# States of a selective scan taken in pairs: one scan over two rows, in place in PSUM

## The chip, the cores and the metric

The kernel runs on the 8 cores of one Trainium2 chip, each core with its own rows and no exchange between them. The metric is the device time of the slowest core in microseconds (us), the median of three runs.

## The reference, cut to what matters

The model is an S4 kernel table, a Mamba-like mixer and a gated low-rank expert layer. The change is in the mixer's recurrence:

```python
delta = jax.nn.softplus(dt @ Wdt.T + dt_bias)
def step(state, xs):
    d_t, B_t, C_t, u_t = xs
    dA = jnp.exp(d_t[..., None] * A)
    state = dA * state + (d_t * u_t)[..., None] * B_t[:, None, :]
    y_t = jnp.einsum('bdn,bn->bd', state, C_t)
    return (state, y_t)
y = jnp.swapaxes(ys, 0, 1) + u * D_param
y = y * jax.nn.silu(gate)
return y @ W_out.T
```

There are 2048 channels and 16 states for each channel.

## The kernel before, in words

Each core owns 320 output tokens (FULL) and 320 tokens ahead of them (WARM). The channels lie on the partitions, in 16 chunks of 128. `scan_part` walks over the chunks c (0 to 15) and in each over the states n (0 to 15): 256 steps k. `front_part` before it makes the inputs, `output_part` after it the rest of the layer.

Of the 320 warm tokens only their sum into the first state of the full tokens is wanted, and the decay from each warm token to the end of the warm part is one exponential of a reversed running sum. So a step does this:

- ScalarE, `factors(k)`: L805 writes `warm_decay` (one PSUM bank) once VectorE has used the last one, L807 writes `full_decay` (two banks in turn).
- GpSimd, L870: `drive` = (step size times u) times B, for two steps at a time (1280 elements per partition: per step 320 warm and 320 full), into a ring of 6 steps.
- VectorE, `warm(k)`, L896: warm decay times warm drive, summed into `s0` (a DVE_READ_ACCUMULATOR record follows it). `scan(k)`, L903: the scan over 320 full tokens, from `full_decay` in PSUM and `drive` in SBUF into `state` in PSUM. `product(k)`, L909: state times C into a ring of 4 buffers `prod`, which lie in `s4T`, `w_place` and `prod`.
- TensorE, L1005: an identity matmul adds the product into `y_ps`.

VectorE's order is written out by hand: scan(k), warm(k+1), product(k). Once a chunk come `spans(c + 1)` after scan n = 10 (L882 finishes the step sizes of the next chunk, L887 is the reversed running sum), `gate(c)` after product n = 15 (L914) and `finish(c - 1)` after product n = 0 (L920). ScalarE works one step ahead, and fills in eight pieces of the next chunk's step sizes (L772 to L783), a diagonal (L799), three pieces of the gate (L789 to L795) and the copies of output units (L821). GpSimd's order in a chunk is: the drives for n = 0, 2, ... 12, then `steps_times_u(c + 1)` (L856), which needs L882 of the next chunk, then the drive for n = 14. A drive waits until the ring's place is free: the drive of step pair g waits for the scans of pair g - 3. TensorE has beside the sums eight gate matmuls a chunk (L958), two for step sizes (L951) and the output units (L982).

The two orders that meet, GpSimd's and VectorE's:

```python
many = 1 if k < 2 else 2
if many == 2 and n % 2:
    continue
need(pool, scan_ok, k + many - RING_U)
pool.tensor_tensor(drive[...], ...).then_inc(drive_ok, many)
if n == SPANS_AT + 2 and c + 1 < DC:
    steps_times_u(c + 1)
```

Of the kernel before, what the change touches and what calls it, by code (L numbers as in the profile page):

```python
# [33 lines left out]
N = 16  # L34
# [611 lines left out]
def scan_part(nc, a, sem, keep):  # L646
# [4 lines left out]
    with ExitStack() as ctx:  # L651
# [7 lines left out]
        RING_U, RING_C = 6, 4  # L659

        span = sb("span", [P, 2, WARM + WARM + FULL])
        rest, warm_step, step = slice(0, WARM), slice(WARM, 2 * WARM), slice(2 * WARM, 2 * WARM + FULL)
        both_steps = slice(WARM, WARM + TOK)
        sp_tmp = sb("sp_tmp", [P, TOK])
        du = sb("du", [P, 2, TOK])
        drive = sb("drive", [P, RING_U, TOK])
        s0 = sb("s0", [P, N])
# [5 lines left out]
        junk, g_sig = s4_room[:, 0:WARM], s4_room[:, WARM:WARM + FULL]  # L673

        own_prod = sb("prod", [P, RING_C - 2, FULL])
        prod = [s4_room[:, WARM + FULL:WARM + 2 * FULL], keep["w_place"][:, W_PLACE - FULL:]] + [own_prod[:, x] for x in range(RING_C - 2)]
# [80 lines left out]
        def _(act):  # L757
            one = keep["one"]

            def step_sizes(part, half, c):  # L760


                x, to = (0, step) if half == FULL_SLOTS else (1, warm_step)
                t = sp_tmp[:, to.start - both_steps.start:to.stop - both_steps.start]
                if part == "x":
                    act.wait_ge(dl_mm, 2 * c + x + 1)
                    if half == FULL_SLOTS:
                        need(act, r_ok, c - 1)
# [31 lines left out]

            def factors(k):
                c = k // N
                act.wait_ge(r_ok, c + 1)
                need(act, warm_ok, k)
                act.activation(warm_decay, span[:, c % 2, rest], ACT.Exp, scale=a_par[:, k:k + 1]).then_inc(wexp_ok, 1)  # L805
                need(act, scan_ok, k - 1)
                act.activation(full_decay[k % 2], span[:, c % 2, step], ACT.Exp, scale=a_par[:, k:k + 1]).then_inc(fexp_ok, 1)  # L807
# [15 lines left out]
            act.wait_ge(sc_set, 2)  # L823
# [4 lines left out]
            factors(0)  # L828
            for c in range(DC):
                for n in range(N):  # L830
                    k = N * c + n
                    if k + 1 < STEPS:
                        factors(k + 1)
# [18 lines left out]
        def _(pool):  # L852
# [5 lines left out]
            for c in range(DC):  # L858
                for n in range(N):
                    k = N * c + n  # L860
                    if n == 0:
                        pool.wait_ge(du_ok, c + 1)
                    if c == 0 and n in BC_FROM:
                        pool.wait_ge(keep["bc_ld"][BC_FROM.index(n)], 2 * DMA)

                    many = 1 if k < 2 else 2
                    if many == 2 and n % 2:
                        continue
                    need(pool, scan_ok, k + many - RING_U)
                    pool.tensor_tensor(drive[:, k % RING_U:k % RING_U + many], du[:, c % 2].unsqueeze(1).broadcast_to([P, many, TOK]),  # L870
                                       b_bc[:, n:n + many], ALU.mult).then_inc(drive_ok, many)
                    if n == SPANS_AT + 2 and c + 1 < DC:
                        steps_times_u(c + 1)

        @block.vector
        def _(dve):
            def spans(c):
# [9 lines left out]
                dve.tensor_tensor_scan(span[:, c % 2, WARM - 2::-1], ones[:, 0:WARM - 1],  # L887
                                       span[:, c % 2, 2 * WARM - 1:WARM:-1], 0.0, ALU.mult, ALU.add).then_inc(r_ok, 1)

            def warm(k):  # L890

                dve.wait_ge(wexp_ok, k + 1)
                dve.wait_ge(drive_ok, k + 1)
                need(dve, scan_ok, k - N + 1)
                need(dve, warm_ok, k)
                dve.scalar_tensor_tensor(out=junk, in0=warm_decay, scalar=1.0, in1=drive[:, k % RING_U, 0:WARM],  # L896
                                         op0=ALU.mult, op1=ALU.mult, accum_out=s0[:, k % N:k % N + 1]).then_inc(warm_ok, 1)

            def scan(k):
                dve.wait_ge(warm_ok, k + 1)  # L900
                dve.wait_ge(fexp_ok, k + 1)
                need(dve, prod_ok, k - 1)
                dve.tensor_tensor_scan(state[k % 2], full_decay[k % 2], drive[:, k % RING_U, WARM:], s0[:, k % N:k % N + 1],  # L903
                                       ALU.mult, ALU.add).then_inc(scan_ok, 1)

            def product(k):
                dve.wait_ge(scan_ok, k + 1)
                need(dve, sum_ok, k - RING_C + 1)
                dve.tensor_tensor(prod[k % RING_C], state[k % 2], c_bc[:, k % N], ALU.mult).then_inc(prod_ok, 1)  # L909
# [12 lines left out]
            dve.memset(span[:, 0, WARM - 1:WARM], 0.0).then_inc(sc_set, 1)  # L922
            dve.memset(span[:, 1, WARM - 1:WARM], 0.0).then_inc(sc_set, 1)
            dve.wait_ge(sc_set, 2)
            spans(0)
            warm(0)
            for c in range(DC):
                for n in range(N):
                    k = N * c + n
                    scan(k)  # L930
                    if n == SPANS_AT and c + 1 < DC:
                        spans(c + 1)
                    if k + 1 < STEPS:
                        warm(k + 1)
                    product(k)
                    if n == GATE_AT:
                        gate(c)
                    if n == 0 and c:
                        finish(c - 1)
# [3 lines left out]
        def _(pe):  # L943
# [46 lines left out]
            for c in range(DC):  # L990
                for n in range(N):
# [12 lines left out]
                    pe.wait_ge(prod_ok, k + 1)  # L1004
                    pe.matmul(y_ps, ident[:], prod[k % RING_C], start=False, stop=(n == N - 1)).then_inc(sum_ok, 1)  # L1005
# [401 lines left out]
```

## Time and profile before

| what | us |
|---|---|
| median of 3 runs | 783.66 |
| lowest, highest | 778.9, 788.71 |
| span of the profiled execution (slowest core, core 6) | 775.2 |
| shortest span of a core | 762.7 |
| what lies around the span, by the median | 8.5 |

The span goes from the first to the last instruction of a core. For the profiled execution no time of its own is given beside its span, so the median less the span, 783.66 - 775.2 = 8.5, stands for what lies around it. The three runs differ by 9.8 from end to end.

### The profile page before, as it was taken

To read this page: it belongs to the slowest core of one execution; us is meant where nothing else is said; L and a number is where in the kernel's file an instruction comes from. 1 tells how busy PE (TensorE), PEld (TensorE's weight loads), DVE (VectorE), ACT (ScalarE), POOL (GpSimd) and SP (SyncE) were. 2 spreads that over 40 slices of the span, in tenths; PEclk is the share of its full clock that TensorE was granted. 3 is DMA by queue.
4 is the path that set the end of the run, shared out by engine and by line. 5 is a ranking of instruction groups with operands and counts; after the bars stand their busy time and mean duration, and the time that the engine had idled before them with its cause. 6 is when DMAs were issued, how large, how long until landed. Compare 5 with 4: busy or idle time off the path is not lost. (4 is left out here: it accounts for less than half of the span.)

```text
span 775.2 us, 8871 instructions; the slowest of 8 cores (762.7 to 775.2 us)
## 1 busy us (share of the span) xinstructions
PE 624.1 (81%) x2206; PEld 323.3 (42%) x2206; DVE 671.7 (87%) x1433; ACT 426.1 (55%) x904; POOL 490.4 (63%) x232
## 2 busy tenths in 40 slices
PE   4979875998953477977878988887988898888897
PEld 3634342557821233433434434443443443443443
DVE  6999695999933499999999999999999999996632
ACT  2423000466643357767867777787787787762100
POOL 0401946235514498988998898898898889891100
PEclk9989988899975679689979999999999999998999
DMA  8212221227339810600000002020010200004401
GB/s 257 72 54 82 81 55 55 58 66 226 114 26 221 211 39 8 239 30 29 0 30 30 0 30 83 1 84 29 23 62 28 86 1 28 1 1 133 155 28 41
DMA packets 21139, 54.18 MB, mean 70 GB/s; under 512 B 4992, under 2 KB 8448, under 8 KB 20448
## 3 DMA queue, kind: packets, MB, share of 16 engines
q1 hardware_dynamic: 20368, 51.05, 22.5%
q10 hardware_dynamic: 720, 2.57, 1.2%
q8 instruction: 17, 0.28, 0.2%
q14 instruction: 34, 0.28, 0.1%
HBM read 51.70 MB, written 1.92 MB: 69 GB/s over the span
## 5 line engine op out<-in xcount | busy, mean ns | idle before, releaser
L870 POOL TENSOR_TENSOR drive<-du,raw_bc 128x1280 f32<-128x1280 f32 (+1 forms) x129 | 367.9, 2878 | 44.5 <-DMA c_bc<-bc_scr 21.8
L903 DVE TENSOR_TENSOR_SCAN state<-full_decay,s,drive 128x320 f32<-128x320 f32 x256 | 225.1, 879 | 0.0
L805 ACT ACTIVATE warm_decay<-span,a_par 128x320 f32<-128x320 f32 x256 | 135.7, 530 | 135.1 <-DVE s4T L896 128.5
L1005 PE MATMUL y_ps<-prod,ident 128*128 128x320 f32 x256 | 109.7, 516 | 56.2 <-DVE prod L909 56.0
L896 DVE SCALAR_TENSOR_TENSOR s4T<-warm_decay,drive 128x320 f32<-128x320 f32 x256 | 120.5, 471 | 26.6 <-issue 17.5
L807 ACT ACTIVATE full_decay<-span,a_par 128x320 f32<-128x320 f32 x256 | 131.2, 513 | 0.0
L581 PE MATMUL u_ps<-xnT,w_place 128*128 128x512 f32 (+1 forms) x304 | 116.5, 546 | 4.5 <-ACT raw_bc L249 4.5
L1005 PEld LDWEIGHTS y_ps<-prod,ident 128*128 128x128 f32 x256 | 44.1, 205 | 124.4 <-DVE prod L909 113.1
L958 PE MATMUL dt_ps<-xnT,w_g_sb 128*128 128x320 f32 x256 | 94.4, 452 | 0.0
L581 PEld LDWEIGHTS u_ps<-xnT,w_place 128*128 128x128 f32 x304 | 55.3, 201 | 63.7 <-issue 58.3
L982 PE MATMUL unit_ps<-w_place,u_all 128*128 128x512 f32 (+1 forms) x156 | 67.8, 605 | 0.8 <-DVE u_all L920 0.8
L401 POOL TENSOR_TENSOR u_all<-u_all,w_place 128x378 f32<-128x378 f32 (+1 forms) x32 | 36.7, 1167 | 49.5 <-ACT w_place L297 49.5
L1005 PE MATMUL y_ps<-s4T,ident 128*128 128x320 f32 x128 | 53.5, 503 | 17.3 <-DVE s4T L909 17.1
L1005 PE MATMUL y_ps<-w_place,ident 128*128 128x320 f32 x128 | 52.8, 496 | 17.9 <-DVE w_place L909 17.7
L909 DVE TENSOR_TENSOR prod<-state,c_bc 128x320 f32<-128x320 f32 x128 | 61.8, 483 | 0.0
L958 PEld LDWEIGHTS dt_ps<-xnT,w_g_sb 128*128 128x128 f32 x256 | 51.1, 200 | 22.3 <-issue 3.3
L856 POOL TENSOR_TENSOR du<-span,u_all 128x640 f32<-128x640 f32 x15 | 31.6, 2108 | 36.4 <-DVE span L882 36.4
L540 DVE SCALAR_TENSOR_TENSOR u_all<-raw_bc,conv_w,u_all 128x378 f32<-128x378 f32 (+1 forms) x96 | 53.9, 625 | 0.0
L1005 PEld LDWEIGHTS y_ps<-s4T,ident 128*128 128x128 f32 x128 | 24.2, 211 | 46.4 <-DVE s4T L909 39.6
L1005 PEld LDWEIGHTS y_ps<-w_place,ident 128*128 128x128 f32 x128 | 22.7, 204 | 49.7 <-DVE w_place L909 43.7
L249 ACT COPY raw_bc<-u_ps 128x512 f32<-128x512 f32 x16 | 9.2, 584 | 55.7 <-PE u_ps L581 55.7
L375 POOL TENSOR_TENSOR u_all<-t_swp,t_hsg 128x2048 f32<-128x2048 f32 x1 | 7.9, 7884 | 48.0 <-DVE t_hsg L493 48.0
(231 smaller groups left out, 847.3 us busy)
## 6 DMA issues: line engine op xcount, KB each, us to landing
w_place<-in_w_u SPq DMA_DIRECT2D x32, 512.0 KB, 4.0
w_g_sb<-in_w_g SPq DMA_DIRECT2D x16, 512.0 KB, 3.4
w_place<-in_w_out SPq DMA_DIRECT2D x4, 1024.0 KB, 5.2
raw_bc<-bc_scr SPq DMA_DIRECT2D x2, 1280.0 KB, 23.7
w_place<-in_w_out SPq DMA_DIRECT2D x2, 1280.0 KB, 12.4
w_place<-in_rows ACTq DMA_DIRECT2D x4, 512.0 KB, 6.8
w_a_sb<-in_w_a SPq DMA_DIRECT2D x1, 2048.0 KB, 13.6
w_b_sb<-in_w_b SPq DMA_DIRECT2D x1, 2048.0 KB, 18.3
```

The costliest lines, as they stand in the source:

```text
L401: pool.tensor_tensor(u, u, packed(sig[kind][c % 2]), ALU.mult).then_inc(u_act[kind], 1)
L540: dve.scalar_tensor_tensor(out=u, in0=r, scalar=tap, in1=u, op0=ALU.mult, op1=ALU.add).then_inc(counter, 1)
L581: last = pe.matmul(out, w_u[:, j % RING_W, m, :], columns[:, m, :], start=(m == 0), stop=(m == KC - 1))
L805: act.activation(warm_decay, span[:, c % 2, rest], ACT.Exp, scale=a_par[:, k:k + 1]).then_inc(wexp_ok, 1)
L807: act.activation(full_decay[k % 2], span[:, c % 2, step], ACT.Exp, scale=a_par[:, k:k + 1]).then_inc(fexp_ok, 1)
L870: pool.tensor_tensor(drive[:, k % RING_U:k % RING_U + many], du[:, c % 2].unsqueeze(1).broadcast_to([P, many, TOK]), b_bc[:, n:n + many], ...
L896: dve.scalar_tensor_tensor(out=junk, in0=warm_decay, scalar=1.0, in1=drive[:, k % RING_U, 0:WARM], op0=ALU.mult, op1=ALU.mult, accum_out=s ...
L903: dve.tensor_tensor_scan(state[k % 2], full_decay[k % 2], drive[:, k % RING_U, WARM:], s0[:, k % N:k % N + 1], ALU.mult, ALU.add).then_inc ...
L909: dve.tensor_tensor(prod[k % RING_C], state[k % 2], c_bc[:, k % N], ALU.mult).then_inc(prod_ok, 1)
L958: mm = pe.matmul(g_ps, w_g[:, c % 2, m, :], xnT[:, m, WARM - HS:WARM - HS + FULL], start=(m == 0), stop=(m == KC - 1))
L982: mm = pe.matmul(unit_ps[to], u_all[:, c, WARM + P * i:WARM + P * i + n], w_out[half][:, c - GROUPS[g][0], :], start=(g == 0 and c == GROU ...
L1005: pe.matmul(y_ps, ident[:], prod[k % RING_C], start=False, stop=(n == N - 1)).then_inc(sum_ok, 1)
```

## The change

- Two states of a chunk, a pair, are scanned by one instruction over 642 elements: in each row of 321 the first element is a zero decay with the first state as its drive, so the scan starts anew there. It works in place: decay and state are one block in PSUM (five banks for two pairs and their warm decays). ScalarE writes the two zeros (`cut`).
- One activation for each step makes full and warm decay together (2 x 320); `span` is laid out as warm steps, full steps, reversed sums for that.
- One product for each pair (2 x 320), into a ring of 2 pairs; TensorE still adds each half by itself.
- `warm` stays one for each step and writes its sum into the drive's first element. Both warms of a pair now wait for both activations of the pair, and the second activation waits for the second warm of the pair before.
- `drive` has the same ring of 3 pairs, in rows of 321. GpSimd's order stays.
- VectorE: scan(pair g), at n = 0 `finish`, at n = 10 `spans`, then the first warm of pair g + 1, the product of g, at the end of a chunk the gate, then the second warm of pair g + 1.

```diff
-        RING_U, RING_C = 6, 4
+        RING_U, RING_C = 3, 2
+        PAIR, SEG = 2, FULL + 1
+        BLOCK = PAIR * SEG
+        decay = ps("decay", [P, 5 * BANK])
+        place = lambda g: 3 * BANK * (g % 2)
+        warm_at = lambda k: place(k // PAIR) + BLOCK if k % PAIR == 0 else 2 * BANK
+        full_at = lambda k: place(k // PAIR) + SEG * (k % PAIR) + 1
...
+            def cut(g):
+                need(act, prod_ok, g - 1)
+                act.copy(by_state(g)[:, :, 0:1], zeros[:].unsqueeze(2)).then_inc(zero_ok, 1)
             def factors(k):
                 act.wait_ge(r_ok, c + 1)
-                need(act, warm_ok, k)
-                act.activation(warm_decay, span[:, c % 2, rest], ...)
-                need(act, scan_ok, k - 1)
-                act.activation(full_decay[k % 2], span[:, c % 2, step], ...)
+                if k % PAIR:
+                    need(act, warm_ok, k - 1)
+                act.activation(both_decays(k), two(span[:, c % 2, step.start:rest.stop]), ...).then_inc(exp_ok, 1)
...
-                    need(pool, scan_ok, k + many - RING_U)
+                    need(pool, scan_ok, k // PAIR - RING_U + 1)
...
             def warm(k):
-                dve.wait_ge(wexp_ok, k + 1)
+                dve.wait_ge(exp_ok, k + PAIR - k % PAIR)
                 dve.wait_ge(drive_ok, k + 1)
+            def scan(g):
+                dve.wait_ge(zero_ok, g + 1)
+                dve.wait_ge(warm_ok, PAIR * (g + 1))
+                dve.tensor_tensor_scan(pair_decay(g), pair_decay(g), full_drive(g), 0.0, ALU.mult, ALU.add).then_inc(scan_ok, 1)
+            def product(g):
+                n = PAIR * g % N
+                dve.wait_ge(scan_ok, g + 1)
+                need(dve, sum_ok, PAIR * (g - RING_C + 1))
+                dve.tensor_tensor(prod[g % RING_C], by_state(g)[:, :, 1:], c_bc[:, n:n + PAIR], ALU.mult).then_inc(prod_ok, 1)
```

What stands on VectorE around `spans` in a middle chunk before (the scan printed as SCALAR_TENSOR_TENSOR with `state` as its output, warm with `s4T,s0`, product with `prod` or its other buffers; first row scan n = 10):

```order
L903 SCALAR_TENSOR_TENSOR state0<-full_decay0,s0,drive 128x320 [waits prod_ok,fexp_ok,warm_ok]
L882 SCALAR_TENSOR_TENSOR span<-span,sp_tmp 128x640 [waits dl_act_warm,dl_act_full]
L887 SCALAR_TENSOR_TENSOR span<-ones,span 128x319 [waits dl_add]
L896 SCALAR_TENSOR_TENSOR s4T,s0<-warm_decay,drive 128x320 [waits scan_ok,warm_ok,drive_ok,wexp_ok]
L909 TENSOR_TENSOR prod<-state0,c_bc 128x320 [waits sum_ok,scan_ok]
L903 SCALAR_TENSOR_TENSOR state1<-full_decay1,s0,drive 128x320 [waits prod_ok,fexp_ok,warm_ok]
L896 SCALAR_TENSOR_TENSOR s4T,s0<-warm_decay,drive 128x320 [waits scan_ok,warm_ok,drive_ok,wexp_ok]
L909 TENSOR_TENSOR prod<-state1,c_bc 128x320 [waits sum_ok,scan_ok]
```

After these rows come scan 12, warm 13, product 12, scan 13 and then warm 14. The same place after the change, first row the scan of n = 10 and 11, last row the first warm of the pair n = 14, 15:

```order
L926 SCALAR_TENSOR_TENSOR decay<-decay,drive 128x642 [waits warm_ok,zero_ok]
L907 SCALAR_TENSOR_TENSOR span<-span,sp_tmp 128x640 [waits dl_act_warm,dl_act_full]
L912 SCALAR_TENSOR_TENSOR span<-ones,span 128x319 [waits dl_add]
L920 SCALAR_TENSOR_TENSOR w_place,drive<-decay,drive 128x320 [waits warm_ok,drive_ok,exp_ok]
L932 TENSOR_TENSOR prod<-decay,c_bc 128x640 [waits sum_ok,scan_ok]
L920 SCALAR_TENSOR_TENSOR w_place,drive<-decay,drive 128x320 [waits warm_ok,drive_ok,exp_ok]
L926 SCALAR_TENSOR_TENSOR decay<-decay,drive 128x642 [waits warm_ok,zero_ok]
L920 SCALAR_TENSOR_TENSOR w_place,drive<-decay,drive 128x320 [waits warm_ok,drive_ok,exp_ok]
```

`spans` stood ahead of three scans of one row up to warm 14; now it stands ahead of one scan of two rows. A scan now comes straight behind the warm that it waits for.

ScalarE around one step before, and around one pair after:

```order
L805 ACTIVATE warm_decay<-span,a_par 128x320 [waits warm_ok,r_ok]
L807 ACTIVATE full_decay<-span,a_par 128x320 [waits scan_ok]
L777 ACTIVATE sp_tmp<-span 128x320 [waits dl_add,dl_cp]
L805 ACTIVATE warm_decay<-span,a_par 128x320 [waits warm_ok,r_ok]
L807 ACTIVATE full_decay<-span,a_par 128x320 [waits scan_ok]
```

The same after the change, with the small copy of zeros ahead of the two wide activations:

```order
L819 COPY decay<-zeros 128x2 [waits prod_ok]
L826 ACTIVATE decay<-span,a_par 128x2x320 [waits r_ok]
L826 ACTIVATE decay<-span,a_par 128x2x320 [waits warm_ok,r_ok]
L793 ACTIVATE sp_tmp<-span 128x320 [waits dl_add,dl_cp]
L788 ACTIVATE span<-dt_ps,dt_bias 128x320 [waits dl_mm]
```

The side pieces, which stood one behind each step's two activations, now stand together behind a pair's.

## Rows read from the trace of the kernel before

**Rows 1.** The page: busy time by engine, then the granted clock in 40 slices.
```profile
PE 624.1 (81%) x2206; PEld 323.3 (42%) x2206; DVE 671.7 (87%) x1433; ACT 426.1 (55%) x904; POOL 490.4 (63%) x232
PEclk9989988899975679689979999999999999998999
```

**Rows 2.** Windows: busy time of each engine, granted clock, DMA share, GB/s.
```profile
340.00:380.00 40.00, 31.90 (x77) 15.77 (x78) 39.76 (x99) 29.61 (x64) 36.89 (x14) 0.83 0.04 15
460.00:500.00 40.00, 36.72 (x112) 17.81 (x112) 39.97 (x99) 32.22 (x69) 35.30 (x13) 1.00 0.11 41
```

**Rows 3.** Groups by line: busy, mean ns, idle before and its releasers.
```profile
L903 DVE TENSOR_TENSOR_SCAN state<-full_decay,s,drive 128x320 f32<-128x320 f32 x256 | 225.1, 879 | 0.0
...
L805 ACT ACTIVATE warm_decay<-span,a_par 128x320 f32<-128x320 f32 x256 | 135.7, 530 | 135.1 <-DVE s4T L896 128.5 <-DVE span L887 2.3
```

**Rows 4.** Timeline of VectorE around `spans` in a middle chunk: start, length, what.
```profile
443.13 0.48 DVE L909 TENSOR_TENSOR w_place<-state,c_bc 128x320 f32<-128x320 f32 x1
443.53 0.88 DVE L903 TENSOR_TENSOR_SCAN state<-full_decay,s,drive 128x320 f32<-128x320 f32 x1
444.32 0.80 DVE L882 SCALAR_TENSOR_TENSOR span<-span,sp_tmp 128x640 f32<-128x640 f32 x1
445.15 0.82 DVE L887 TENSOR_TENSOR_SCAN span<-ones,span 128x319 f32<-128x319 f32 x1
445.89 0.47 DVE L896 SCALAR_TENSOR_TENSOR s4T<-warm_decay,drive 128x320 f32<-128x320 f32 x1
446.28 0.08 DVE L896 DVE_READ_ACCUMULATOR s4T<-warm_decay,drive 128x1 f32 x1
446.28 0.49 DVE L909 TENSOR_TENSOR prod<-state,c_bc 128x320 f32<-128x320 f32 x1
...
450.66 0.47 DVE L896 SCALAR_TENSOR_TENSOR s4T<-warm_decay,drive 128x320 f32<-128x320 f32 x1
```

**Rows 5.** Timeline of VectorE at the first steps.
```profile
228.98 0.82 DVE L886 TENSOR_TENSOR du<-span,u_all 128x640 f32<-128x640 f32 x1
235.44 0.49 DVE L896 SCALAR_TENSOR_TENSOR s4T<-warm_decay,drive 128x320 f32<-128x320 f32 x1 [4.89 <-POOL drive L870]
235.85 0.08 DVE L896 DVE_READ_ACCUMULATOR s4T<-warm_decay,drive 128x1 f32 x1
235.97 0.89 DVE L903 TENSOR_TENSOR_SCAN state<-full_decay,s,drive 128x320 f32<-128x320 f32 x1
```

**Rows 6.** Timeline of VectorE at the last step.
```profile
702.68 0.88 DVE L903 TENSOR_TENSOR_SCAN state<-full_decay,s,drive 128x320 f32<-128x320 f32 x1
703.59 0.49 DVE L909 TENSOR_TENSOR prod<-state,c_bc 128x320 f32<-128x320 f32 x1
705.61 0.49 DVE L920 TENSOR_TENSOR u_all<-y_ps,s_gate 128x320 f32<-128x320 f32 x1 [1.13 <-PE y_ps L1005]
```

**Rows 7.** Timeline of GpSimd around the same `spans`.
```profile
439.77 2.91 POOL L870 TENSOR_TENSOR drive<-du,raw_bc 128x1280 f32<-128x1280 f32 x1 [0.27 <-DVE state L903]
445.20 2.11 POOL L856 TENSOR_TENSOR du<-span,u_all 128x640 f32<-128x640 f32 x1 [2.52 <-DVE span L882]
447.27 11.48 POOL L870 TENSOR_TENSOR drive<-du,raw_bc 128x1280 f32<-128x1280 f32 x4
```

**Rows 8.** One line of the kernel, L856: lengths min/median/max in ns, first and last start.
```profile
L856 POOL TENSOR_TENSOR du<-span,u_all x15: 2102/2108/2117, 276.1 to 668.6; 128x640 f32<-128x640 f32 x15
```

**Rows 9.** Timeline of ScalarE behind the same `spans`.
```profile
446.46 0.53 ACT L805 ACTIVATE warm_decay<-span,a_par 128x320 f32<-128x320 f32 x1 [2.19 <-DVE s4T L896]
446.93 0.51 ACT L807 ACTIVATE full_decay<-span,a_par 128x320 f32<-128x320 f32 x1
```

**Rows 10.** Groups of ScalarE by form: three widths of a copy.
```profile
L821 ACT COPY u_all<-unit_ps 128x512 f32<-128x512 f32 x14 | 7.9, 568 | 0.0
...
L1079 ACT COPY o_xnT<-o_ps 128x1024 f32<-128x1024 f32 x2 | 2.0, 1012 | 7.3 <-PE o_ps L1238 7.3
...
L240 ACT ACTIVATE mv<-mv 128x1 f32<-128x1 f32 x5 | 1.0, 203 | 0.2
```

More of the change, by code:

```diff
@@ L657, in scan_part @@
         s4T, w_out, w_last, partial = keep["s4T"], keep["w_out"], keep["w_last"], keep["partial"]
-        RING_U, RING_C = 6, 4
-        span = sb("span", [P, 2, WARM + WARM + FULL])
-        rest, warm_step, step = slice(0, WARM), slice(WARM, 2 * WARM), slice(2 * WARM, 2 * WARM + FULL)
-        both_steps = slice(WARM, WARM + TOK)
+        RING_U, RING_C = 3, 2
+        PAIR, SEG = 2, FULL + 1
+        BLOCK = PAIR * SEG
+        BANK = 512
+        span = sb("span", [P, 2, WARM + FULL + WARM])
+        warm_step, step, rest = slice(0, WARM), slice(WARM, WARM + FULL), slice(WARM + FULL, WARM + FULL + WARM)
+        both_steps = slice(0, TOK)
         sp_tmp = sb("sp_tmp", [P, TOK])
         du = sb("du", [P, 2, TOK])
-        drive = sb("drive", [P, RING_U, TOK])
-        s0 = sb("s0", [P, N])
+        drive = sb("drive", [P, RING_U, 2 * BLOCK])
+        zeros = sb("zeros", [P, PAIR])
         s_gate = sb("s_gate", [P, FULL])
@@ L803, in factors, with pair_factors @@
                 act.wait_ge(r_ok, c + 1)
-                need(act, warm_ok, k)
-                act.activation(warm_decay, span[:, c % 2, rest], ACT.Exp, scale=a_par[:, k:k + 1]).then_inc(wexp_ok, 1)
-                need(act, scan_ok, k - 1)
-                act.activation(full_decay[k % 2], span[:, c % 2, step], ACT.Exp, scale=a_par[:, k:k + 1]).then_inc(fexp_ok, 1)
+                if k % PAIR:
+                    need(act, warm_ok, k - 1)
+                act.activation(both_decays(k), two(span[:, c % 2, step.start:rest.stop]), ACT.Exp, scale=a_par[:, k:k + 1]).then_inc(exp_ok, 1)
+            def pair_factors(g):
+                cut(g)
+                for m in range(PAIR):
+                    factors(PAIR * g + m)
             def unit_out(j):
@@ L831, in _ @@
                     k = N * c + n
-                    if k + 1 < STEPS:
-                        factors(k + 1)
+                    if n % PAIR == 0 and k + PAIR < STEPS:
+                        pair_factors(k // PAIR + 1)
                     if c + 1 < DC:
@@ L886, in spans @@
                     dve.tensor_tensor(du[:, 0], steps, u_all[:, 0], ALU.mult).then_inc(du_ok, 1)
-                dve.tensor_tensor_scan(span[:, c % 2, WARM - 2::-1], ones[:, 0:WARM - 1],
-                                       span[:, c % 2, 2 * WARM - 1:WARM:-1], 0.0, ALU.mult, ALU.add).then_inc(r_ok, 1)
+                dve.tensor_tensor_scan(span[:, c % 2, rest.stop - 2:rest.start - 1:-1], ones[:, 0:WARM - 1],
+                                       span[:, c % 2, warm_step.stop - 1:warm_step.start:-1], 0.0, ALU.mult, ALU.add).then_inc(r_ok, 1)
@@ L899, in scan @@
[L899 to L909, printed above, removed]
+                dve.scalar_tensor_tensor(out=junk, in0=decay[:, warm_at(k):warm_at(k) + WARM], scalar=1.0, in1=warm_drive(k),
+                                         op0=ALU.mult, op1=ALU.mult, accum_out=first_state(k)).then_inc(warm_ok, 1)
@@ L920, in finish @@
                 dve.tensor_tensor(u_all[:, c, WARM:], y_ps, s_gate[:], ALU.mult).then_inc(y_ok, 1)
-            dve.memset(span[:, 0, WARM - 1:WARM], 0.0).then_inc(sc_set, 1)
-            dve.memset(span[:, 1, WARM - 1:WARM], 0.0).then_inc(sc_set, 1)
-            dve.wait_ge(sc_set, 2)
+            for x in range(2):
+                dve.memset(span[:, x, rest.stop - 1:rest.stop], 0.0).then_inc(sc_set, 1)
+            dve.memset(zeros[:], 0.0).then_inc(sc_set, 1)
+            dve.wait_ge(sc_set, 3)
             spans(0)
-            warm(0)
+            for k in range(PAIR):
+                warm(k)
             for c in range(DC):
-                for n in range(N):
+                for n in range(0, N, PAIR):
                     k = N * c + n
-                    scan(k)
+                    g = k // PAIR
+                    scan(g)
+                    if n == 0 and c:
+                        finish(c - 1)
                     if n == SPANS_AT and c + 1 < DC:
                         spans(c + 1)
[L933 to L936, printed above, removed]
+                    if k + PAIR < STEPS:
+                        warm(k + PAIR)
+                    product(g)
+                    if n == N - PAIR:
                         gate(c)
-                    if n == 0 and c:
-                        finish(c - 1)
+                    if k + PAIR < STEPS:
+                        warm(k + PAIR + 1)
             finish(DC - 1)
@@ L1003, in _ @@
                         pe.matmul(y_ps, d_diag[:, c % 2], u_all[:, c, WARM:], start=True, stop=False)
[L1004 to L1005 removed]
+                    pe.wait_ge(prod_ok, k // PAIR + 1)
+                    pe.matmul(y_ps, ident[:], prod[(k // PAIR) % RING_C][:, k % PAIR], start=False, stop=(n == N - 1)).then_inc(sum_ok, 1)
                     if n == N - 1 and c + 2 < DC:
```

36 lines of the change are left out of this document (19 added, 17 removed).

## The prediction

> **What bounds the kernel now.** I read the page first, then the windows, the groups by line, and the timelines of VectorE, GpSimd and ScalarE at one place, around `spans` in a middle chunk. The page shows VectorE busiest (87%), TensorE next (81%) [rows 1]. The windows say where: in the stretch of the steps VectorE is busy 39.76 of 40 us and 39.97 of 40 us, TensorE 31.90 and 36.72 [rows 2]. So VectorE sets the time of the 256 steps, and a busy engine of which nothing waits must be made to do less. The granted clock is 0.83 in the first of these windows and 1.00 in the second, and VectorE is as full in both: TensorE's level (2.4 GHz, or 1.2 GHz for a part of the window) decides nothing here. ScalarE idles 135.1 us ahead of L805, nearly all of it for VectorE [rows 3]: it has room, by its sum.
>
> GpSimd is the one to look at closely. A drive for two steps takes 2.91 us [rows 7], two steps on VectorE (450.66 - 445.89) / 3 x 2 = 3.18 us [rows 4]. In a chunk it needs 8 x 2.87 (11.48 / 4, start to start) + 2.07 for `du` = 25.0 us of a chunk of (668.6 - 276.1) / 14 = 28.04 us [rows 7, 8]. Its 3 us of slack lie all at one place: it sits 2.52 us until L882 [rows 7], and then has `du` and the drive of n = 14, 15 to make. That drive starts at 447.27 and ends at 450.17; warm 14 takes it at 450.66 [rows 4, 7]. With 0.08 us from one engine to the next (445.12, the end of L882, to 445.20) the margin is 0.4 us.
>
> **The change on VectorE, step by step.** A following instruction that waits for nothing starts about 0.08 us before the end of the record ahead of it: product to scan 0.40 for 0.48, scan to L882 0.79 for 0.88, warm to product 0.39 for 0.47 [rows 4].
>
> The scan over 642. No row has a scan of that width. Below: L887 scans 319 elements in SBUF in 0.82 us, and a plain product of 640 elements in SBUF takes 0.82 too [rows 4, 5]. A plain one goes from 0.48 us at 320 to 0.82 at 640, 1.05 ns an element and 0.15 fixed; so a scan costs as much per element as two plain ones, 2.08 ns, and the same 0.15; L903 with its output in PSUM has 0.06 more. 642 elements then take 0.879 + 322 x 0.00208 = 1.55 us, 1.46 start to start. Above: all of it by the element, 2 x 0.879 = 1.76, 1.67 start to start. I take 1.46, as the two 0.82 agree so well. In place in one PSUM block is in no row; a reason for a gain I don't see, a loss is a rival below.
>
> The Trainium skill (DVE: opcode table, instruction layouts, handler registers and perf-mode slots, section Datapath and trigger behaviour) says that the built-in tensor_tensor_scan runs at half throughput. By that rule the lower value holds at any width; the row shows it at one width only.
>
> The product over 640: 0.48 + 0.33 = 0.82, 0.74 start to start, against 2 x 0.40. The two warms stay, 0.39 each where what follows doesn't wait for them. But the second warm now stands straight ahead of the scan that waits for its sum. This stands once in the trace, at the first step: the warm starts at 235.44, its accumulator record ends at 235.93, the scan starts at 235.97 [rows 5]. That is 0.53 in place of 0.39, 0.13 more with rounding. The last scan and its product show the same kind of step, 0.91 in place of 0.79 [rows 6], and L882 to L887 0.83 for a record of 0.80 [rows 4].
>
> A pair: 1.46 + 0.39 + 0.74 + 0.53 = 3.12 us in place of 3.18. 128 pairs: -7.7 us. Most of what the wide scan and product save (0.12 + 0.06) goes back in that one dependence. `spans`, gate and finish cost what they cost.
>
> The Trainium skill (VectorE: DVE Perf Modes, section The DRAIN you can't avoid) reports that a semaphore after each of 8 copies cost nothing against one after the last. By that rule the warm would pass on in 0.39 and a pair take 2.99. The rows above show 0.91 against 0.79 for a scan, so I go by the rows.
>
> **GpSimd at `spans`.** Let L882 end at 445.12, as in the rows. `du` starts at 445.20, the drive of n = 14, 15 at 447.27, its end is 450.17, VectorE can have it at 450.25: nothing of this is touched (same elements, rows of 320 in place of 1280; I take 2.90 for it). VectorE meanwhile: L887 445.15, warm 12 445.89, product 446.28, warm 13 447.02, scan 447.55, and warm 14 would start at 449.01, not at 450.66, since one scan of two rows stands between where three single steps stood. It waits 450.25 - 449.01 = 1.24 us. That is in 15 chunks, the last has no `spans`: +18.6 us. What is queued behind warm 14 on VectorE is all of the rest, so the wait is on the path in full. Afterwards GpSimd makes 2.87 against 3.12 and gets ahead again.
>
> **ScalarE.** Its chain in a pair: the copy of zeros waits for the product of the pair before; then two activations; then both warms of the next pair. The end of the product is 0. Copy starts at 0.09 (446.36 to 446.46 [rows 4, 9]), 0.15 long (0.203 [rows 10] less the overlap). An activation of 640: copies from 512 to 1024 grow 0.444 us, 0.87 ns an element [rows 10]; 0.51 + 0.28 = 0.79, start to start 0.46 + 0.28 = 0.74 [rows 9]. So 0.24, 0.98, end 1.77, VectorE has it at 1.85. VectorE needs it when the scan lets the next warm go: -0.08 + 0.53 + 1.46 = 1.91. It is hidden by 0.06 us only. Its side pieces have from 1.77 to 3.21, 1.4 us, for at most two of 0.45 and now and then a unit copy: they fit, or miss by 0.1. I cost ScalarE at nothing; the bound above is with both widths by the element (2 x 0.53 = 1.06), in the rivals. ScalarE's total, some 2.6 of 3.12 us, fits too.
>
> **TensorE** adds two halves behind each product instead of one. `finish` waited 1.13 us at the very end already [rows 6]; a longer product and one more sum behind it add about 0.8. Inside, `finish` has the gate, a warm and a scan (2.4 us) for two sums. At the start, the first scan needs two drives instead of one, but the stretch waits for GpSimd and DMAs either way: nothing.
>
> **Sum.** -7.7 + 18.6 + 0.8 = +11.7. Span 775.2 + 11.7 = 786.9; with 8.5 around it, 795.4. The median shown was 783.7: 1.5% slower. Within 2% is what a measurement of this kernel can tell from no change, so I call it the same: 795.
>
> **The rivals.**
>
> Cheaper than thought (1): the wait at warm 14 doesn't come, since GpSimd is faster than its rows, or warm to scan costs 0.39. Without the wait: 795 - 18.6 = 776. Without the dependence: 128 x 0.13 = 16.6 less, but warm 14 is early by 0.13 more in 15 chunks, 1.9 back: 780. For it: one row only for the dependence. Against: the rows of GpSimd are very even (2102 to 2117 ns [rows 8]). Chance 0.13.
>
> The scan's fixed part is large (2): if it took one plain clock an element (1.05 ns), 642 would take 0.88 + 0.34 = 1.22, 0.34 less a pair: -43, and warm 14 waits 0.34 more in 15 chunks, +5: 757. Against: the agreement of the two 0.82. Chance 0.07.
>
> ScalarE's chain takes the place of the scan as what lets the warm go (3): its place is the first warm of a pair, it decides from 0.06 us on, and each 0.01 beyond costs 1.1 us (128 pairs less the 15 at which VectorE waits for GpSimd anyhow). With 1.06 for each activation: 0.24 + 0.98 + 1.06 + 0.08 = 2.36, 0.45 over, x 113 = +51: 846. With 0.1 more for each activation, 0.14 over: +16: 811. For it: it is the tightest place, an activation over two parts in different banks is in no row. Against: widths grow gently in all rows of ScalarE. This is the case on the slow side, taken at 0.14, with the chance below. Chance 0.13.
>
> The scan costs by the element, or in place in PSUM costs that much (4): +0.21 a pair, +26.9, and the wait at warm 14 shrinks by 0.21 x 15 = 3.2: +24: 819. Chance 0.12.
>
> That the change doesn't do what it says: the number of scans and products can't be other than 128 by the order; no chance left for it.
>
> **How the numbers follow.** Forecast 795, chance 0.55, its own range 787 to 804. Faster by over 2% (under 768) is rival 2 and a rest of rival 1: 0.09. Slower by over 2% (over 799.3) are rivals 3 and 4, 0.25 less a little, and a fifth of the forecast's own: 0.35. The rest, 0.56, is within 2%. The range reaches down to rival 1 (776) and up to rival 4 (819); rival 2 and the far part of rival 3 are left out.
>
> **What would show it.** Scan records 128 x 1.55 us, products 0.82; from the start of a pair's second warm to the scan 0.53; 15 waits of VectorE for GpSimd's drive, near 1.2 us each, all at n = 14; a chunk of 28.7 to 28.8 us in place of 28.04; next to no wait of a warm for the activations, whose records are near 0.79. I am wrong if the scan's length is off by over 0.1, if the warms wait for ScalarE in most pairs, or if the 15 waits are missing.

## The result, and the profile after

The changed kernel took 808.54 us (median of 6 runs, 797.69 to 811.88) beside 785.1 us for the kernel before (6 runs): ratio 1.0221, 95% interval 1.014 to 1.0301. Run again later beside the kernel before on one chip it was 798.85 against 777.17: 1.0275, 1.0249 to 1.0302. So it is slower by 2 to 3%, 22 us in the second comparison. Forecast were 795, and 11.7 us more than before. (Four of the six runs of the first comparison were in a slower state of the chip; they lift that median and stay out of the ratio.)

The page of the changed kernel: span 795.9 (775.2 before), VectorE less busy than before in us and in share [rows 1].

```profile
span 795.9 us, 7866 instructions; the slowest of 8 cores (783.6 to 795.9 us)
PE 613.6 (77%) x2206; PEld 328.1 (41%) x2206; DVE 656.2 (82%) x1178; ACT 385.3 (48%) x776; POOL 489.1 (61%) x232
```

Where VectorE was busy 39.8 and 40.0 of 40 us [rows 2], the windows now show 35.0 and 34.5:

```profile
340.00:380.00 40.00, 26.30 (x65) 13.72 (x66) 35.01 (x69) 22.14 (x45) 34.48 (x14) 0.80 0.10 28
460.00:500.00 40.00, 32.34 (x97) 14.14 (x96) 34.54 (x67) 24.46 (x49) 34.06 (x13) 0.96 0.16 55
```

So the change did cut VectorE's work, and gave it waits. The groups of the lines that answer to [rows 3] (mean ns of one behind the busy time, then idle time before them):

```profile
L826 ACT ACTIVATE decay<-span,a_par 128x640 f32<-128x640 f32 x256 | 194.7, 790 | 10.2 <-DVE w_place L920 7.9 <-DVE span L912 2.2
L926 DVE TENSOR_TENSOR_SCAN decay<-decay,drive 128x642 f32<-128x642 f32 x128 | 192.3, 1503 | 13.6 <-DVE w_place L920 0.5
L920 DVE SCALAR_TENSOR_TENSOR w_place<-decay,drive 128x320 f32<-128x320 f32 x256 | 122.6, 479 | 48.2 <-POOL drive L894 41.0 <-ACT decay L826 7.2
```

The timeline of VectorE around `spans` (L907, L912), the place of [rows 4]:

```profile
454.69 1.50 DVE L926 TENSOR_TENSOR_SCAN decay<-decay,drive 128x642 f32<-128x642 f32 x1
456.10 0.81 DVE L907 SCALAR_TENSOR_TENSOR span<-span,sp_tmp 128x640 f32<-128x640 f32 x1
456.94 0.82 DVE L912 TENSOR_TENSOR_SCAN span<-ones,span 128x319 f32<-128x319 f32 x1
457.68 0.47 DVE L920 SCALAR_TENSOR_TENSOR w_place<-decay,drive 128x320 f32<-128x320 f32 x1
...
458.07 0.82 DVE L932 TENSOR_TENSOR prod<-decay,c_bc 128x640 f32<-128x640 f32 x1
458.81 0.48 DVE L920 SCALAR_TENSOR_TENSOR w_place<-decay,drive 128x320 f32<-128x320 f32 x1
...
459.40 1.50 DVE L926 TENSOR_TENSOR_SCAN decay<-decay,drive 128x642 f32<-128x642 f32 x1
462.05 0.49 DVE L920 SCALAR_TENSOR_TENSOR w_place<-decay,drive 128x320 f32<-128x320 f32 x1 [1.15 <-POOL drive L894]
```

The scan is 1.50 us long, 1.41 start to start; the product 0.82 and 0.74; a pair's first warm to the product 0.39; its second warm to the scan 0.59 (458.81 to 459.40). The pair is 1.41 + 0.39 + 0.74 + 0.59 = 3.13 or 3.14 us, against 3.18 before. The last row is warm 14, for which VectorE idles 1.15 us until GpSimd's drive is there. Start to start the loss is 1.24 us, since a warm that waits for nothing starts 1.41 behind the scan (459.40 + 1.41 = 460.81), and this one starts at 462.05. GpSimd's timeline answers to [rows 7]: `du` starts at 456.99, the drive of n = 14, 15 at 459.06.

```profile
456.99 2.11 POOL L880 TENSOR_TENSOR du<-span,u_all 128x640 f32<-128x640 f32 x1 [4.03 <-DVE span L907]
459.06 11.46 POOL L894 TENSOR_TENSOR drive<-du,raw_bc 128x1280 f32<-128x1280 f32 x4
```

An idle time of 1.14 or 1.15 us stands there in each of the 15 chunks. The starts of L907 give the length of a chunk, first of an early, then of a late one:

```profile
365.59 0.81 DVE L907 SCALAR_TENSOR_TENSOR span<-span,sp_tmp 128x640 f32<-128x640 f32 x1
396.21 0.81 DVE L907 SCALAR_TENSOR_TENSOR span<-span,sp_tmp 128x640 f32<-128x640 f32 x1
...
631.23 0.81 DVE L907 SCALAR_TENSOR_TENSOR span<-span,sp_tmp 128x640 f32<-128x640 f32 x1
659.96 0.81 DVE L907 SCALAR_TENSOR_TENSOR span<-span,sp_tmp 128x640 f32<-128x640 f32 x1
```

The late one is 28.73 us, against 27.83 in the trace of before (the mean of 28.04 in [rows 8] holds some longer early chunks). (From here on, the early chunks are 1 to 5, the late ones 8 to 14.) The early one is 30.62. There ScalarE waits for TensorE, and VectorE behind it for an activation. ScalarE's timeline in that chunk:

```profile
384.72 0.53 ACT L788 ACTIVATE span<-dt_ps,dt_bias 128x320 f32<-128x320 f32 x1 [2.43 <-PE dt_ps L979]
385.14 0.17 ACT L819 COPY decay<-zeros 128x2 f32<-128x2 f32 x1
385.23 1.52 ACT L826 ACTIVATE decay<-span,a_par 128x640 f32<-128x640 f32 x2
```

and VectorE's at the same time:

```profile
383.79 1.50 DVE L926 TENSOR_TENSOR_SCAN decay<-decay,drive 128x642 f32<-128x642 f32 x1
386.78 0.49 DVE L920 SCALAR_TENSOR_TENSOR w_place<-decay,drive 128x320 f32<-128x320 f32 x1 [1.49 <-ACT decay L826]
```

L788 is a side piece, the step sizes of the next chunk. The activations behind it follow it without a gap, and the warm at 386.78 starts right behind their end (386.75). TensorE was at its lower level there. In the windows the granted clock is the figure behind the five busy times, and VectorE is the third of these:

```profile
371.00:376.00 5.00, 1.38 (x5) 0.71 (x5) 4.36 (x10) 2.07 (x5) 5.00 (x3) 0.83 0.25 97
376.00:381.00 5.00, 5.00 (x9) 2.49 (x10) 4.61 (x11) 2.74 (x6) 5.00 (x3) 0.50 0.00 0
381.00:386.00 5.00, 5.00 (x12) 2.56 (x11) 4.18 (x7) 2.57 (x7) 5.00 (x3) 0.65 0.00 0
```

Before its fall to 0.50 (1.2 GHz) TensorE had been busy 1.38 of 5 us. The kernel before had such stretches too, and its VectorE stayed full in them:

```profile
401.00:406.00 5.00, 5.00 (x10) 2.49 (x10) 5.00 (x13) 2.95 (x7) 5.00 (x3) 0.50 0.00 0
```

One more wait is new inside the chunks: `finish` (L943) waits for TensorE's last sums, 0.18 us in five early chunks and 1.80 in chunk 7, where the granted clock is 0.66 (466 to 471 us). It got no experiment of its own.

```profile
470.64 0.49 DVE L943 TENSOR_TENSOR u_all<-y_ps,s_gate 128x320 f32<-128x320 f32 x1 [1.80 <-PE y_ps L1033]
```

That gives three theories of the loss, each with an edit: GpSimd's order, the dependence of the scan on the warm ahead of it, and the late side piece.

### The profile page after: what moved, and what is told of

Its sections match the earlier page's. It is cut to its first block and busy times, and to the rows that moved or that the text cites. A ratio compares the mean times of both kernels' runs of the same rounds, so it can differ in the third digit from the quotient of the medians.

```text
span 795.9 us, 7866 instructions; the slowest of 8 cores (783.6 to 795.9 us)
## 1 busy us (share of the span) xinstructions
PE 613.6 (77%) x2206; PEld 328.1 (41%) x2206; DVE 656.2 (82%) x1178; ACT 385.3 (48%) x776; POOL 489.1 (61%) x232
## 5 line engine op out<-in xcount | busy, mean ns | idle before, releaser
L926 DVE TENSOR_TENSOR_SCAN decay<-decay,drive 128x642 f32<-128x642 f32 x128 | 192.3, 1503 | 13.6 <-DVE w_place L920 0.5
L826 ACT ACTIVATE decay<-span,a_par 128x640 f32<-128x640 f32 x256 | 194.7, 790 | 10.2 <-DVE w_place L920 7.9
L920 DVE SCALAR_TENSOR_TENSOR w_place<-decay,drive 128x320 f32<-128x320 f32 x256 | 122.6, 479 | 48.2 <-POOL drive L894 41.0
L1033 PE MATMUL y_ps<-prod,ident 128*128 128x320 f32 x256 | 103.7, 506 | 61.6 <-DVE prod L932 61.5
L1033 PE MATMUL y_ps<-s4T,ident 128*128 128x320 f32 x256 | 100.8, 494 | 63.5 <-DVE s4T L932 63.4
L1033 PEld LDWEIGHTS y_ps<-s4T,ident 128*128 128x128 f32 x256 | 48.1, 206 | 118.7 <-DVE s4T L932 97.9
L819 ACT COPY decay<-zeros 128x2 f32<-128x2 f32 x128 | 21.1, 165 | 152.5 <-DVE prod L932 86.9
L932 DVE TENSOR_TENSOR prod<-decay,c_bc 128x640 f32<-128x640 f32 x64 | 52.5, 820 | 0.0
L932 DVE TENSOR_TENSOR s4T<-decay,c_bc 128x640 f32<-128x640 f32 x64 | 52.4, 819 | 0.0
L788 ACT ACTIVATE span<-dt_ps,dt_bias 128x320 f32<-128x320 f32 x31 | 16.4, 529 | 41.5 <-PE dt_ps L979 40.9
```

Of the source, the lines that this page charges most:

```text
L826: act.activation(both_decays(k), two(span[:, c % 2, step.start:rest.stop]), ACT.Exp, scale=a_par[:, k:k + 1]).then_inc(exp_ok, 1)
L920: dve.scalar_tensor_tensor(out=junk, in0=decay[:, warm_at(k):warm_at(k) + WARM], scalar=1.0, in1=warm_drive(k), op0=ALU.mult, op1=ALU.mult ...
L926: dve.tensor_tensor_scan(pair_decay(g), pair_decay(g), full_drive(g), 0.0, ALU.mult, ALU.add).then_inc(scan_ok, 1)
L932: dve.tensor_tensor(prod[g % RING_C], by_state(g)[:, :, 1:], c_bc[:, n:n + PAIR], ALU.mult).then_inc(prod_ok, 1)
L1033: pe.matmul(y_ps, ident[:], prod[(k // PAIR) % RING_C][:, k % PAIR], start=False, stop=(n == N - 1)).then_inc(sum_ok, 1)
```

## The experiments

Each experiment was measured beside the kernel before, and its ratio is to that one. The changed kernel's own ratio is 1.0275 (experiment 8), so what an edit of it gains is read from the difference to 1.0275.

**1. `du` behind the drive of n = 14.**

```diff
-                    if n == SPANS_AT + 2 and c + 1 < DC:
+                    if n == N - 2 and c + 1 < DC:
                         steps_times_u(c + 1)
```

> The changed kernel with one order altered on GpSimd: du of the next chunk is made behind the drive of n = 14, 15, not ahead of it. Theory A (VectorE's 15 waits of 1.15 us at n = 14 are GpSimd's du standing ahead of that drive): the 15 waits go, a chunk falls from 28.73 to about 27.6 us, the span by 15 x 1.15 = 17 us, to about 779. Rival B (GpSimd as a whole is too slow, the wait only shows there): the waits move to the first warm of the next chunk and the chunk stays near 28.7. Either way GpSimd's own records stay at 2.90 and 2.11 us.

Measured: 780.19 against 778.59, ratio 1.0014 (0.9988 to 1.0041); span 780.6. The 15 waits are gone, GpSimd's records are as long as before, and a late chunk takes 27.47 us:

```profile
620.39 0.81 DVE L907 SCALAR_TENSOR_TENSOR span<-span,sp_tmp 128x640 f32<-128x640 f32 x1
647.87 0.81 DVE L907 SCALAR_TENSOR_TENSOR span<-span,sp_tmp 128x640 f32<-128x640 f32 x1
```

Theory A holds: a late chunk is 1.26 us shorter, and the ratio falls by 0.026, some 20 us. GpSimd's total was not the matter, its order was. With this one edit a late chunk is shorter than before the change (27.83), yet the time is no better: chunk 1 takes 32.0 us, chunks 2 to 5 28.5 to 29.4, chunk 7 30.9.

**2. Two scans of 321 in place of one of 642.**

```diff
-                dve.wait_ge(warm_ok, PAIR * (g + 1))
-                dve.tensor_tensor_scan(pair_decay(g), pair_decay(g), full_drive(g), 0.0, ALU.mult, ALU.add).then_inc(scan_ok, 1)
+                for m in range(PAIR):
+                    row = slice(SEG * m, SEG * m + SEG)
+                    dve.wait_ge(warm_ok, PAIR * g + m + 1)
+                    ins = dve.tensor_tensor_scan(pair_decay(g)[:, row], pair_decay(g)[:, row], full_drive(g)[:, row], 0.0, ALU.mult, ALU.add)
+                ins.then_inc(scan_ok, 1)
```

> The changed kernel with the scan over 642 taken apart into two in-place scans over 321, the second of which waits for the second warm; the rest as it is. Theory A (the merged scan saves one fixed part, about 0.08 us start to start, but stands straight behind the warm that it waits for, 0.59 us from that warm's start in place of 0.40): each scan of 321 takes about 0.83 us, 0.75 start to start; the warm-to-scan step falls to 0.40; a pair goes from 3.14 to about 3.03 us, and the span gets some 12 us shorter (128 x 0.11 less 15 x 0.11), near 784. Rival B (the wait costs nothing, the merged scan is what saves): warm to scan stays at 0.59 and the span gets 128 x 0.08 = 10 us longer, near 806.

Measured: 789.59 against 778.59, ratio 1.0132 (1.0092 to 1.0172); span 784.5. The timeline of its VectorE:

```profile
443.79 0.48 DVE L920 SCALAR_TENSOR_TENSOR w_place<-decay,drive 128x320 f32<-128x320 f32 x1
...
444.19 0.82 DVE L935 TENSOR_TENSOR prod<-decay,c_bc 128x640 f32<-128x640 f32 x1
444.93 0.48 DVE L920 SCALAR_TENSOR_TENSOR w_place<-decay,drive 128x320 f32<-128x320 f32 x1
...
445.33 1.55 DVE L928 TENSOR_TENSOR_SCAN decay<-decay,drive 128x321 f32<-128x321 f32 x2
446.79 0.48 DVE L920 SCALAR_TENSOR_TENSOR w_place<-decay,drive 128x320 f32<-128x320 f32 x1
```

The two scans take 1.46 us start to start where one took 1.41; warm to scan falls from 0.59 to 0.40. A pair is 3.00 us (443.79 to 446.79), 0.14 less. Theory A holds: merging the scans saves 0.05 us a pair and costs 0.19. The ratio falls by 0.014, some 11 us, of the 128 x 0.14 = 18; VectorE's idle time at warm 14 grows to 1.29 us each, and its waits for activations grow from 7.2 to 8.3 us in all.

**3. ScalarE's warm pieces one step later.**

```diff
-                            for half, order in ((FULL_SLOTS, (1, 2, 5, 7)), (WARM_SLOTS, (3, 4, 6, 8))):
+                            for half, order in ((FULL_SLOTS, (1, 2, 5, 7)), (WARM_SLOTS, (4, 5, 6, 8))):
```

> The changed kernel with two of ScalarE's side pieces one step later: the warm half's first piece from n = 3 to n = 4 and its second from n = 4 to n = 5, so that they stand behind the next pair's two activations. Theory A (in chunks 1 to 6, where TensorE is at its lower level, that piece waits for its product and holds back the activations behind it): VectorE's waits for an activation (7.2 us in 7 places) go, chunks 1 to 5 fall from 30.3 to 30.6 us to about 28.9, the span gets 7 to 9 us shorter, near 788. Rival B (TensorE itself is late there, and passes its delay on by the sums): the waits turn into waits for sums and the span stays within 3 us.

Measured: 791.78, ratio 1.0165 (1.0112 to 1.0219). VectorE waits for no activation in its trace, and an early chunk takes 29.02 us:

```profile
363.31 0.81 DVE L907 SCALAR_TENSOR_TENSOR span<-span,sp_tmp 128x640 f32<-128x640 f32 x1
392.33 0.81 DVE L907 SCALAR_TENSOR_TENSOR span<-span,sp_tmp 128x640 f32<-128x640 f32 x1
```

Theory A holds, and the ratio falls by 0.011, some 9 us. TensorE's windows there still show 0.50 and 0.59, so the level fell as before, and in the early chunks it hurt almost only through the side piece (`finish` still waits 0.18 us). In chunk 7 the edit gains nothing: `finish` waits 2.39 us for TensorE's sums, at a granted clock of 0.51 (461 to 466 us), and the chunk takes 31.2.

```profile
371.00:376.00 5.00, 4.36 (x8) 1.89 (x7) 4.90 (x8) 3.19 (x6) 5.00 (x3) 0.50 0.01 2
```

**4. The kernel before with each instruction behind the one it waits for.**

```diff
-                    if k + 1 < STEPS:
-                        warm(k + 1)
                     product(k)
+                    if k + 1 < STEPS:
+                        warm(k + 1)
```

> The kernel before with VectorE's order in a step changed from scan(k), warm(k+1), product(k) to scan(k), product(k), warm(k+1): same instructions, but product now stands straight behind the scan that it waits for, and the next scan straight behind the warm that it waits for. Theory A (a wait for the instruction just ahead costs 0.12 to 0.19 us): a step goes from 1.59 to about 1.86 (scan to product 0.91 for 0.79, warm to scan 0.53 for 0.39), 256 x 0.26 = 67 us, a span near 842. Rival B (such a wait costs nothing): the span stays at 775 to 780.

Measured: 835.97, ratio 1.0734 (1.0678 to 1.0791); span 833.3. One step:

```profile
441.16 0.48 DVE L896 SCALAR_TENSOR_TENSOR s4T<-warm_decay,drive 128x320 f32<-128x320 f32 x1
...
441.69 0.89 DVE L903 TENSOR_TENSOR_SCAN state<-full_decay,s,drive 128x320 f32<-128x320 f32 x1
442.61 0.49 DVE L909 TENSOR_TENSOR prod<-state,c_bc 128x320 f32<-128x320 f32 x1
443.02 0.48 DVE L896 SCALAR_TENSOR_TENSOR s4T<-warm_decay,drive 128x320 f32<-128x320 f32 x1
```

443.02 - 441.16 = 1.86 us for 1.59. This is the price of a wait for the instruction just ahead, by itself: 0.27 for the two of a step, so 0.13 for each. A late chunk takes 31.71 us, 3.9 more and not 16 x 0.27 = 4.3, since `spans`, the gate and `finish` each stand once between two that depend on each other; so the span grew by 58 us, less than the 67 expected. The same instructions in another order cost 7%.

**5. All three edits together.**

> The changed kernel with all three edits of the first experiments together: du behind the drive of n = 14, 15; two scans of 321 in place of one of 642; ScalarE's warm pieces one step later. Theory (the three losses are separate): the waits of 1.15 us go (17 us), a pair costs 3.00 in place of 3.14 (128 x 0.14 = 18 us), the waits for late activations go (9 us). A chunk falls from 28.73 to about 26.4 us, against 27.83 in the kernel before; the span to about 755, the time to about 760, 2 to 2.5% under the kernel before. Rival (with VectorE this fast ScalarE's chain or GpSimd's 25.0 us a chunk ends last): a chunk stays at 27 or more, with waits for one of these in most pairs.

Measured: 757.14 against 777.17, ratio 0.9742 (0.9721 to 0.9762); span 754.7, a late chunk 26.35 us, no wait for ScalarE or GpSimd behind the first chunk. VectorE is full again, although the clock in this window is no higher than it was in [rows 2]:

```profile
340.00:380.00 40.00, 34.40 (x86) 18.83 (x85) 39.31 (x90) 27.28 (x56) 37.72 (x14) 0.77 0.04 15
```

The three losses are separate and add up: 798.85 - 757.14 = 42 us, where the edits one by one gained about 20, 11 and 9. (The 44 expected were 17, 18 and 9.) This kernel beats both. What it has over the kernel before is not the merged scan, which it no longer has: a pair takes 3.00 us for 3.18, of which the product gives 0.06 (0.74 for 2 x 0.40) and the scans 0.12 (1.46 for 2 x 0.79). A scan of 321 elements takes 0.82 us in place of L903's 0.88. It works in place and starts from a constant, and which of the two it is wasn't tried.

**6. Both warms ahead of the product.**

```diff
                         warm(k + PAIR)
+                        warm(k + PAIR + 1)
                     product(g)
                     if n == N - PAIR:
                         gate(c)
-                    if k + PAIR < STEPS:
-                        warm(k + PAIR + 1)
```

> The changed kernel with both warms of the next pair ahead of the product, so that no scan stands straight behind its warm. Theory A (ScalarE's chain, copy of zeros and two activations, hangs on the product and has to be done by the end of the scan): warm to product and product to scan are 0.40 and 0.74, but the product now ends only at the scan's start, the chain of 1.7 us has just the scan of 1.41 to hide in, and each first warm waits 0.3 to 0.5 us for an activation; a pair takes 3.3 to 3.45 us, a chunk 29.5 to 31 us, the span 810 to 830. Rival B (ScalarE has enough room): the pair takes 2.95 us and the span gets some 20 us shorter.

Measured: 837.8, ratio 1.0791 (1.0739 to 1.0844); span 832.8. A pair:

```profile
543.39 0.48 DVE L920 SCALAR_TENSOR_TENSOR w_place<-decay,drive 128x320 f32<-128x320 f32 x1
...
544.01 0.49 DVE L920 SCALAR_TENSOR_TENSOR w_place<-decay,drive 128x320 f32<-128x320 f32 x1
...
545.16 1.49 DVE L926 TENSOR_TENSOR_SCAN decay<-decay,drive 128x642 f32<-128x642 f32 x1
546.92 0.49 DVE L920 SCALAR_TENSOR_TENSOR w_place<-decay,drive 128x320 f32<-128x320 f32 x1 [0.27 <-ACT decay L826]
```

The pair takes 3.53 us, more than either theory said. The wait for ScalarE is there, and in most pairs smaller than I expected (0.27, with once or twice a chunk one of 1.1; the scan is followed by 0.35 us in all here). What I had overlooked is that the second warm waits for the first (they share their scratch output): 0.62 from one to the other, 0.22 over the free step. So the order by which the changed kernel parts its warms was right for two reasons.

**7. The kernel before with `du` behind the drive.** The edit is that of the first experiment.

> The kernel before with only GpSimd's order altered: du of the next chunk behind the drive of n = 14. Theory A (that order costs nothing before the change, as warm 14 comes three scans after the running sum and has 0.4 us of margin): chunk 27.83, span and time as before within 0.5%. Rival B (the order is better by itself, whatever the pairing): shorter by over 1%.

Measured: 796.06 against 777.17, ratio 1.0258 (1.0231 to 1.0284): slower, so both theories fail. The trace shows another thing at `spans`: L882 takes 2.22 us in place of 0.80 [rows 4].

```profile
450.97 2.22 DVE L882 SCALAR_TENSOR_TENSOR span<-span,sp_tmp 128x640 f32<-128x640 f32 x1
453.23 0.82 DVE L887 TENSOR_TENSOR_SCAN span<-ones,span 128x319 f32<-128x319 f32 x1
```

GpSimd at the same time:

```profile
449.62 2.90 POOL L870 TENSOR_TENSOR drive<-du,raw_bc 128x1280 f32<-128x1280 f32 x1 [0.28 <-DVE state L903]
453.28 2.11 POOL L856 TENSOR_TENSOR du<-span,u_all 128x640 f32<-128x640 f32 x1 [0.76 <-DVE span L882]
```

The drive of n = 14, 15 is released by the scan of n = 9, one step ahead of `spans`, and runs until 452.52; L882, which reads two tensors in SBUF, ends 0.67 after it. L882 is 1.41 us longer in 13 chunks and 1.0 in the last; in the first one it was long before too (3.35, here 2.78). Together that is the 19 us. The Trainium skill (SBUF — State Buffer, section Who interferes with whom) has it that a VectorE instruction with two SBUF inputs contends with a GpSimd instruction that reads SBUF, and that the ports they share are an exclusive lock; the trace agrees, as the 0.67 us that L882 runs behind the drive's end are most of the 0.80 that it takes alone. In the changed kernel with the same edit (experiment 1) this drive is released a pair (3.14 us) ahead of `spans` and is over in 2.90: L907 stays at 0.81 there behind the first chunk.

**8. The changed kernel again.**

> The changed kernel, unaltered, beside the others on one chip. Chunks 8 to 14 at 28.73 us with one wait of 1.15 us each; chunks 1 to 5 at 29 to 31 us; a ratio to the kernel before between 1.014 and 1.030.

Measured: 1.0275, as said above; the late chunks 28.73, the early five 30.62 each.

**9. The kernel before with the third experiment's edit.**

> The kernel before with ScalarE's warm pieces one step later (n = 4 and 5 in place of 3 and 4), the same edit as in the third experiment. Theory A (before the change ScalarE had room for the late piece: three waits of 0.2 to 0.8 us in all): the span gets at most 2 us shorter, the time stays within 0.5%. Rival B (that edit by itself is what made the kernel of all three edits faster than before): over 1% shorter.

Measured: 777.15 against 780.55, ratio 0.9963 (0.9939 to 0.9987): 0.4% faster, by the interval 0.1 to 0.6%, as in theory A. So the gain of experiment 5 over the kernel before isn't this edit's, and by experiment 7 it isn't that of `du`'s place either.

**10. TensorE's gaps filled.**

```diff
+                    if c <= 4 and n >= 12:
+                        pe.matmul(unit_ps[:, 0:FULL], ident[:], c_bc[:, 0], start=True, stop=True)
                     pe.wait_ge(prod_ok, k // PAIR + 1)
```

> The changed kernel with one more matmul of 320 columns for each step n = 12 to 15 of chunks 0 to 4 on TensorE, into the idle bank of the output units, read by nobody; the result is the same. Theory A (at the ends of these chunks TensorE has only its sums, its granted level falls to 1.2 GHz, and that makes the next chunk's step-size product late): with the gaps filled the level stays up, the waits of 1.5 us for an activation in chunks 1 to 5 go, and these chunks fall from 30.6 to about 28.9 us. Rival B (the level falls for another reason, or TensorE is late by its queue): the granted clock in these stretches stays near 0.5 and the chunks stay at 30.6 or get longer by the added work.

Measured: 794.77, ratio 1.0189 (1.0148 to 1.023). The clock stays up in the first two windows below and falls less in the third (0.66, where two windows of the changed kernel had 0.50 and 0.65), and VectorE has no wait for an activation in chunks 1 to 5, which take 28.7 to 29.1 us (one, at the start, 30.9):

```profile
340.00:345.00 5.00, 4.00 (x13) 2.24 (x12) 4.69 (x11) 3.04 (x8) 5.00 (x3) 0.95 0.33 111
345.00:350.00 5.00, 4.50 (x15) 2.19 (x14) 4.79 (x10) 3.26 (x6) 5.00 (x3) 1.00 0.01 2
371.00:376.00 5.00, 5.00 (x14) 2.93 (x13) 4.63 (x9) 2.87 (x6) 5.00 (x3) 0.66 0.00 0
461.00:466.00 5.00, 5.00 (x10) 1.30 (x8) 2.51 (x7) 1.08 (x2) 5.00 (x3) 0.50 0.01 2
```

Theory A holds: the lower level was what made the side piece late, and useless work takes it away. Chunk 7, behind the filled ones, got longer in this run (33.5 for 31.1), which takes back over a third of that. The trace shows where: the level falls there instead (the last window), `finish` waits 2.39 us for TensorE's sums and a warm 2.21 us for an activation, 4.6 of the 4.8 us over a late chunk. What filling that stretch too would give wasn't tried.

## Why the prediction was right or wrong

The direction and the main mechanism were right, the size was half: 11.7 us forecast, 22 measured, and the class (within 2%) was missed by a little. Point by point:

- *The scan over 642.* 1.55 forecast, 1.50 measured. The reading of the two 0.82 as half rate was right: from 321 elements (0.82, experiment 2) to 642 it is 2.1 ns an element. The fixed part was 0.05 too high: L903 takes its first state as a pointer and does not work in place, the wide scan takes a constant and does. One of the two may be why; neither was tried alone.
- *The pair's second warm straight ahead of the scan.* 0.53 forecast, 0.59 measured. The accumulator's end to the scan is 0.10 here and 0.04 before, where the sum was the pointer and not an element of the tensor. The two errors cancel, and that is luck: the pair costs 3.14 for 3.12. Experiments 2 and 4 show the mechanism.
- *GpSimd at `spans`.* 1.24 forecast, start to start, and 1.24 measured (the trace's idle time of 1.15 counts from the end of the scan's record), 15 times. This term was right. Experiment 1 shows it.
- *A late chunk.* It is 0.90 us longer than before the change, for the forecast 1.24 - 8 x 0.06 = 0.76; x 15 that is 13.5 us for 11. This part of the sum was nearly right. That the late chunk of 28.73 lies in the forecast 28.7 to 28.8 is luck: the forecast set out from 28.04, a late chunk before took 27.83.
- *"TensorE's level decides nothing here"*: this is the step that failed. I read from [rows 2] that VectorE was full at 0.83 and took it for the changed kernel too. ScalarE's side pieces stand in one queue with the activations, and at the lower level ScalarE waits up to 2.43 us for the product that its piece needs. Before the change ScalarE had slack for it: VectorE waited 0.77 twice and 0.21 once in the early chunks. With two steps in one go it had none: five chunks of 30.62, 1.9 us over a late one (experiment 8). Chunks 1 to 7 are 12.3 us over late ones there, 4.6 before: 7.7 us, the rest of the 22. The early chunks make up most of it, and experiments 3 and 10 show their cause from two sides. Chunk 7 is 2.3 us over a late one, and there most of it is another wait, that of `finish` for TensorE's sums (1.8 us), for which the forecast had 2.4 us of room and no loss.
- *The end.* +0.8 forecast; from the start of the last product to `finish` it is 2.26 us for 2.02, so +0.24.
- *"ScalarE is hidden by 0.06 us only"*: right as to the place, wrong as to what would push it over. Its activations were 0.79 as forecast; the side pieces' own waits were the danger, not their lengths.
- *The rule that a semaphore costs nothing extra* (the Trainium skill, VectorE: DVE Perf Modes, section The DRAIN you can't avoid) was weighed and not followed. The measurement decides, experiment 4 for these instructions: a wait for the instruction just ahead adds 0.13 us, twice a step.

## What to carry to other kernels

Merging two instructions on a full engine saves one fixed part (0.05 to 0.06 us here), but it also makes the merged one wait for the last of its inputs: look at what stands just ahead of it, since a wait for that costs 0.13 to 0.22 us. After such a merge, count again what every other engine has to do between two of its instructions: a margin in steps shrinks when steps are joined, though no duration changed. And a side piece in a queue brings its own waits with it; place it where its input is ready even at TensorE's lower level.

## What the runs showed of the hardware that I had not expected

- A VectorE instruction with two inputs in SBUF took 2.22 us in place of 0.80 while a GpSimd instruction was running (experiment 7). Idle time of GpSimd ahead of `spans` had kept it short.
- A scan in place in one PSUM block, over a bank's end, cost nothing extra: 1.50 us for 642 elements, where two of 321 take 1.46 start to start. A product of 640 read from that block took 0.82, as one in SBUF did [rows 5].
- Extra matmuls that nobody reads kept TensorE at or nearer its upper level (0.95 to 1.00 between 340 and 350 us, where the changed kernel had 0.86 and 0.50) and made VectorE's waits for activations go in the filled chunks; behind them the level fell, and waits came there (experiment 10).
